# VectorE's program of the small attentions as eight units in sequence, beside two looping engines

**Profiler page.** The page is one execution under the profiler, slowest core; times in us unless marked ns, Lnnn a source line. Parts: engine busy times, 40 slices in busy tenths (PEclk is TensorE's granted clock), DMA queues, the critical chain, the costliest instruction groups (busy, mean ns, idle before and its releaser), DMA issues. The chain is left out here.

```text
span 2302.4 us, 41823 instructions
## 1 busy us (share of the span) xinstructions
PE 1943.4 (84%) x13358; PEld 1170.6 (51%) x13361; DVE 1606.2 (70%) x4426; ACT 1127.2 (49%) x1705; POOL 746.0 (32%) x500
## 2 busy tenths in 40 slices
PE   6699999569999999999624468999988589999998
PEld 4267777336666666666412232333336323333776
DVE  5969999545555656565488666767638578784898
ACT  1055555235666666666412122655565226566554
POOL 0347676325555655555300000000005100000665
PEclk9999999779999999999867565878799659899999
DMA  1056666200000000000000051101004311000664
GB/s 41 0 127 145 150 145 142 44 3 1 3 2 2 0 2 2 0 2 0 11 0 0 7 134 33 30 16 30 16 7 104 118 35 30 29 28 2 154 148 106
DMA packets 59631, 106.69 MB, mean 46 GB/s; under 512 B 10084, under 2 KB 44164, under 8 KB 52344
## 3 DMA queue, kind: packets, MB, share of 16 engines
q1 hardware_dynamic: 58792, 104.42, 19.2%
q10 hardware_dynamic: 720, 0.79, 0.1%
HBM read 90.56 MB, written 14.56 MB: 46 GB/s over the span
## 5 line engine op out<-in xcount | busy, mean ns | idle before, releaser
L1295 POOL TENSOR_TENSOR a_e_lo_sb<-a_e_sb,a_e_hi_sb 128x1024 fp32r<-128x1024 f32 x192 | 351.5, 1835 | 323.8 <-ACT a_e_hi_sb L1437 322.2
L1923 ACT ACTIVATE a_e_sb<-a_pair 128x1024 f32<-128x1024 f32 (+3 forms) x384 | 305.1, 812 | 201.4 <-PE a_pair L1819 139.2
L989 POOL TENSOR_TENSOR e_hidden_sb<-e_prod_sb,e_share_sb 128x512 f32<-128x512 f32 x224 | 336.6, 1522 | 158.2 <-DVE e_prod_sb L953 134.3
L962 DVE TENSOR_TENSOR e_hid_lo_sb<-e_hidden_sb,e_hid_hi_sb 128x512 fp32r<-128x512 f32 x224 | 268.2, 1199 | 0.2
L1452 ACT ACTIVATE a_e_sb<-a_ps 128x1024 f32<-128x1024 f32 x192 | 155.4, 810 | 174.4 <-PE a_ps L1348 174.3
L915 ACT ACTIVATE e_silu_sb<-e_pg 128x512 f32<-128x512 f32 x224 | 134.0, 598 | 197.8 <-PE e_pu L845 197.8
L1779 PE MATMUL a_bank<-a_k_sb,a_q_sb 48*128 48x512 bf16 (+3 forms) x768 | 191.5, 385 | 46.1 <-DMA a_k_sb<-a_k_parts 28.3
L1841 PE MATMUL a_po<-a_e_sb,a_vv_sb 128*32 128x256 f32 (+2 forms) x2792 | 221.3, 394 | 0.3
L1744 POOL COPY a_vv_sb<-a_v_sb 128x288 f32 (+1 forms) x16 | 7.3, 454 | 585.7 <-PE a_po L1841 493.4
L953 DVE TENSOR_TENSOR e_prod_sb<-e_pu,e_silu_sb 128x512 f32<-128x512 f32 x224 | 153.5, 685 | 27.5 <-ACT e_silu_sb L915 27.5
L1972 DVE TENSOR_REDUCE a_neg_max_left_sb<-a_bank 128x1 f32<-128x512 f32 x256 | 158.4, 684 | 20.1 <-PE a_bank L1779 19.8
(11 more groups left out here) (337 smaller groups left out, 4211.1 us busy)
## 6 DMA issues: line engine op xcount, KB each, us to landing
e_share_sb<-e_shares SPq DMA_DIRECT2D x112, 512.0 KB, 6.3
e_gu_sb<-in_e_w SPq DMA_DIRECT2D x56, 128.0 KB, 5.4
a_q_parts<-a_q_part_sb SPq DMA_DIRECT2D x24, 256.0 KB, 3.3
a_q_sb<-a_q_parts SPq DMA_DIRECT2D x64, 96.0 KB, 2.4
a_k_sb<-a_k_parts SPq DMA_DIRECT2D x48, 96.0 KB, 2.5
e_dn_sb<-in_e_w SPq DMA_DIRECT2D x56, 64.0 KB, 6.0
a_k_parts<-a_k_part_sb SPq DMA_DIRECT2D x12, 256.5 KB, 7.7
a_k_parts<-a_k_part_sb SPq DMA_DIRECT2D x12, 256.0 KB, 3.6
```

What stands on the lines that cost most here:

```text
L962: nc.vector.tensor_tensor(h_lo[par][:, columns(g)], hidden[:, g, :], h_hi[par][:, columns(g)].bitcast(F32), ALU.subtract).then_inc(hidden_ ...
L989: nc.gpsimd.tensor_tensor(hidden[:, g, :], prod[g % 2][:, :], share[par][:, columns(g)], ALU.mult).then_inc(hidden_done, 1)
L1295: nc.gpsimd.tensor_tensor(e_lo[slot][:, :, lo:], e[slot][:, :, lo:], e_hi[slot][:, :, lo:].bitcast(F32), ALU.subtract).then_inc(e_split, 1)
L1923: nc.scalar.activation(e[e_at[st]][:, 2 * j:2 * j + 2, lo:], got[:, :, lo:], ACT.Exp, scale=scale).then_inc(exp_done, 1)
```

**Old kernel.**

| what | value |
|---|---|
| time, median of 3 (lowest, highest) | 2288.37 us (2284.2, 2304.42) |
| profiled execution, its own time | 2304.21 us |
| span of the profiled execution | 2302.4 us |
| granted TensorE clock, mean over the span | 0.875 |
| PE busy | 1943.4 us (84%) |
| VectorE (DVE) busy | 1606.2 us (70%) |
| ScalarE (ACT) busy | 1127.2 us (49%) |
| window 1440 to 1660 us (layer 2): DVE's idle time before L1966 put down to "issue" | 48.8 us in 53 gaps |
| window 1920 to 2090 us (layer 3): the same | 14.9 us in 25 gaps |

**Task.**

```python
Q, K, V = (heads(W_Q), heads(W_K), heads(W_V))        # 16 heads of 8
scores = jnp.einsum('bhqd,bhkd->bhqk', Q, K) / D_HEAD ** 0.5
causal = jnp.triu(jnp.full((S, S), -jnp.inf, dtype=scores.dtype), k=1)
probs = jax.nn.softmax(scores + causal, axis=-1)
out = jnp.einsum('bhqk,bhkd->bhqd', probs, V)
return out.transpose(0, 2, 1, 3).reshape(B, S, D_MODEL) @ W_o
```

**Change tried.** VectorE's program of `stage_attend` no longer calls `over_units` but a new `each_unit`, which writes all eight units one after the other with constant indices, so that semaphore targets and addresses are constants. The one-element memset in front of the reduction of the diagonal tiles is gone. All else stays: PE and ScalarE still run `over_units`.

```diff
+        def each_unit(unit):
+
+            for u in range(2 * LOOPS):
+                unit(u // 2, u % 2, (((u - 1) // 2, (u - 1) % 2) if u else None), (((u + 1) // 2, (u + 1) % 2) if u + 1 < 2 * LOOPS else None))
+
         def over_units(eng, unit):
 
             unit(0, 0, None, (0, 1))
...
                 if kind == "max" and on_diagonal(m):
                     j, t, part = what
                     lo, hi = trial_keys(m)
-                    nc.vector.memset(mark[:, 16 + 2 * m + x:17 + 2 * m + x], 0.0)
                     ins = nc.vector.tensor_tensor_reduce(
                         out=dump[:, 0:hi - lo], in0=bank[:, 0:hi - lo], in1=above[:, GRP - (hi - lo):], scale=-1.0,
...
-            over_units(dve, unit)
+            each_unit(unit)
```

**After the run.** New time over old: 0.9933, so faster.

The change made the kernel faster by 0.67%. The median is 2283.14 us over 22 runs (2269.28 to 2294.44), against 2300.61 us over 22 runs of the kernel before (2277.74 to 2311.57), a ratio of 0.9933 with a 95% interval of 0.9909 to 0.9956, or 10 to 21 us off. The kernel before was measured anew for this, so its median is 12 us above the three runs that were known earlier. The 15 us forecast compare with 15.4 us (0.0067 of 2300.6 us).

What follows compares the result with a forecast made beforehand. Both attention stages were taken as bound by PE, about 94% busy, with VectorE coupled through three banks. 10 (layer 3) + 1 (layer 2) + 4 (memsets, constant targets) = 15 us off 2288 gave 2273 us, 8 times in 10 between 2257 and 2290.

Steps and rivals of the forecast that it cites:

- the term for layer 3: Layer 3's pass boundaries: without VectorE's two jumps back, 10 us of the 13 us extra there come back.
- 11 us: Both attention stages: the 10 us forecast for layer 3 and the 1 us for layer 2, from VectorE's jumps back.
- the last 4: Both stages: PE's shorter waits for VectorE without memsets, with constant semaphore targets in place of register work, 4 us.
- forecast 1 us: Layer 2's boundary: PE's own 3.27 us stall stays and hides VectorE's jump; 0 to 2 us gained, say 1.
- The feared reverse: Both stages: code loading paid at each of seven unit boundaries, giving 2355 us; held unlikely, 0.07 for over 1% slower.

**Why the prediction was right, and where only by its sum.**

The kernel took 15.4 us less (0.67% of 2300.6 us; interval 10 to 21 us), where 15 us were forecast. The direction and the size hold, and the term for layer 3 holds in the traces. That the sum came within 1 us is in part luck. In timed runs, writing the units in sequence with the memsets kept gained 6 us (2 to 10), where 11 us and a share of the last 4 were forecast, and two memsets in front of each reduction cost 7 us (3 to 12) over none, where at most 4 us were forecast for taking the one away: the two misses lie in opposite directions.

**The main cause that could be shown: VectorE no longer jumps back in layer 3.** The forecast was that VectorE stands still at its loop's jump back, that PE waits for it and then runs at a lower clock, and that this costs 10 us. Before, VectorE stood still for 2.9 us at each of two pass boundaries there, PE waited 2.1 us for the bank, and the clock granted to PE then fell to 1.2 GHz. With eight units in sequence the seven intervals of the stage, each from one reduction to the same one of the next unit, sum to 209.3 us, before to 220.5 us. With the sequence but the memsets kept it was 210.1 us, with the sequence in that layer alone 210.2 us, and with the loop kept there (the sequence in layer 2 alone) 220.3 us. In all, two traces with the loop in layer 3 have 220.3 and 220.5 us, and seven in sequence with at most one memset have 209.2 to 211.3 us. One jump in place of two left one gap (3.2 us on VectorE, a wait of 2.4 us on PE) exactly where VectorE still jumped, although PE, ScalarE and SyncE jumped at both places. That is 10.3 us of stage time for two jumps, of which PE's waits are 4.2 us; the rest goes with the lower clock that followed. Three intervals of the kernel before, the first and the last with a jump, show it for the same 350 matmul records, and rows of 2 us each from 1970 us on show it behind the wait that ended at 1971 us; the columns are the window, its length, the busy time (instructions) of PE, PEld, DVE, ACT and POOL, the granted clock, and the DMA:

```profile
1965.94:2002.65 36.71, 33.99 (x350) 12.43 (x352) 26.54 (x118) 19.92 (x27) 0.45 (x1) 0.77 0.08 22
2002.65:2031.18 28.53, 27.33 (x350) 11.14 (x353) 26.01 (x118) 19.92 (x27) 0.45 (x1) 1.00 0.09 28
2031.18:2064.86 33.68, 30.88 (x350) 12.09 (x352) 26.45 (x119) 19.94 (x27) 0.46 (x1) 0.85 0.08 24
```

```profile
1970.00:1972.00 2.00, 0.96 (x9) 0.29 (x9) 1.70 (x10) 0.00 (x0) 0.00 (x0) 0.78 0.04 10
1972.00:1974.00 2.00, 2.00 (x28) 0.97 (x24) 1.42 (x10) 0.81 (x1) 0.00 (x0) 0.50 0.00 0
...
1978.00:1980.00 2.00, 2.00 (x19) 0.84 (x12) 0.39 (x4) 0.38 (x1) 0.00 (x0) 0.50 0.01 2
1980.00:1982.00 2.00, 2.00 (x27) 0.81 (x26) 1.18 (x9) 0.26 (x1) 0.00 (x0) 0.66 0.02 4
1982.00:1984.00 2.00, 2.00 (x32) 0.72 (x24) 1.83 (x13) 1.49 (x3) 0.00 (x0) 1.00 0.00 0
```

For about 10 us PE worked at half the clock, which by an estimate from these rows costs it up to 5 us; with the wait of 2.1 us that is up to 7 us, against the 6.8 us by which this interval is longer than the one at the same place after (36.7 and 29.9 us). The timed kernels agree with 10.3 us only at the edge of their intervals: the sequence with the memsets kept gave a ratio of 0.9973 (0.9955 to 0.9992), 2 to 10 us.

**Why a jump costs 3 us.** Two packets of VectorE's instruction queue, 8 KB each (0.12 MB in 15 packets), landed around the boundary of the kernel before, and none around the same place after; with one jump left there were two around that jump and none where the other had been. Over the kernel the packets went from 57 to 39. The Trainium skill, in "Runtime: NRT & Kernel Launch", section "Instruction fetch mechanics", says that prefetch is sequential and that a taken branch to a target outside the loaded window waits for a load. This case's traces agree, with a stall of 2.9 to 3.2 us at each jump; they show the packets beside the stall, and no run varied the size of the loop to show that the load is what it waits for.

**Layer 2: no gain from VectorE's jumps (forecast 1 us).** The forecast was that PE's own stall at the boundary hides VectorE's, and this agrees. There PE itself stood for 2.9 to 3.7 us, waiting for nothing that the profile shows, in every kernel traced, VectorE looping or not. With the sequence in layer 2 alone the ratio was 0.9992 (0.9960 to 1.0023), too wide to tell a gain of 1 us from none. The 9.7 us by which the traces before and after differ there cannot be put down to the jumps: with VectorE's loop the stage took 268.8 us in another trace, and in sequence 278.2 us in a third.

**The memsets and the constant targets (forecast 4 us) were probably the mis-sized term.** The forecast reasoned that the memsets lie beneath the reductions, so that little but PE's shorter waits for VectorE could be gained, and beneath them they do lie: 512 instructions went and VectorE's busy time fell by 1.1 us. An interval of layer 3 at full clock got 0.15 us shorter, 1 us a stage. But the whole change, repeated, ran at 0.9920 (0.9896 to 0.9945), while on the same chip two memsets in front of each reduction gave 0.9966 (0.9943 to 0.9990) in mean times 7.4 us apart, with a 95% interval of 3 to 12 us, so that 4 us are not excluded by this pair alone. The mean granted clock was 0.885 and 0.882. Over 34 runs of the kernel before on that chip, a mean clock higher by 0.001 went with 1.7 us less, so this difference in clock goes with 5 of the 7.4 us. The removal paid, then, mostly where the trace of one execution cannot price it: units of layer 2 that hold no jump of PE take 32.0 to 37.9 us for the same matmuls, depending on how long the clock is low in them. Why the clock falls less often without the memsets stays open. PE's waits just ahead of the first fall were equal to 0.01 us in a unit whose clock fell and in one whose clock did not; the memsets placed behind the reductions (0.9977, 0.9949 to 1.0005) did not settle whether it is their time or their place. Nor was it tested whether the mere number of instructions in VectorE's program matters. The share of the constant targets in the 4 us was not measured by itself; it is part of the 6 us of the sequence.

**The feared reverse did not come.** Straight code could have paid the 3 us at all seven unit boundaries. None of the intervals after shows such a gap in layer 3, and VectorE's code was loaded in fewer packets, not more.

**What to carry to other kernels.**

Where two engines hand buffers to each other with little slack, the hardware loop of either can be paid by both: look at each pass boundary for an engine that stands with nothing to wait for, and for the engine that waits on it right after, and price it by the whole unit, with the clock that falls after the wait. Write out the loop of the engine whose stall the other waits for; where the bottleneck stalls at its own jump, as PE did in layer 2 here, the others' jumps can be hidden and their loops may stay. And before a stage's difference between two traces is put down to a change, list its units in several traces: here the same stage took 260 to 278 us, 260 and 265 us of them with one and the same kernel.

**What the runs showed of the hardware.**

- A jump back cost VectorE 2.9 to 3.2 us of standing still in layer 3, whose code came in packets of 8 KB; PE's jump in the same stage cost nothing that shows and loaded nothing there, while in layer 2, at the boundary near 1526 us, two packets of its queue were loaded and it stood 3.3 us. The Trainium skill, in "Runtime: NRT & Kernel Launch", section "Instruction fetch mechanics", gives PE a buffer of 2048 instructions and most other engines 512; PE's pass in layer 3 has about 1400 recorded instructions (two units of 350 matmuls and 352 weight loads), in layer 2 about 1630, both without its waits and register work, which have no records. Both counts are below 2048, so that by this estimate the first may fit and the second not only if the uncounted instructions make the difference; no run here shows it.
- A one-element memset in front of a reduction has a record of 59 ns but starts beneath the neighbour's, and lengthens the distance of two reductions by about 10 ns (0.61 to 0.62 us for 128x512 at full clock).
- Executions of the kernel before on one core spread over 25 to 30 us in each of three sessions (standard deviation 6 to 8 us), and their time follows the mean granted clock with a correlation of -0.84 to -0.90. On one chip its mean was 2298.3 us in one session and 2288.9 us in a later one.
